# Constants landed as bf16, one load semaphore per weight, and the routing of sequences 1 to 3 batched in the fill of a routed-attention block

### What does this kernel compute?

```python
xn = _layernorm(x)                                  # x: 32 sequences x 256 tokens x 128
# attention: 16 heads of 64, 4 key/value heads, 4 nodes per head, each token joins 2 of them
logits = (x @ wr).reshape(B, N, H, K_NODES)
tk_vals, tk_idx = top_k(logits, 2); tk_w = softmax(tk_vals)
member = one_hot(tk_idx, 4).sum(-2) > 0
pos = cumsum(member, axis=2) - member               # rotary position: rank among the node's tokens
for n in range(4):
    qr, kr = q * cos[pos_n] + rot(q) * sin[pos_n], k * cos[pos_n] + rot(k) * sin[pos_n]
    scores = where(causal & member_n, qr @ kr.T * 64 ** -0.5, -1e9)
    outs[n] = softmax(scores) @ v
y = (tk_w[..., None] * take_along_axis(outs, tk_idx)).sum(nodes) @ wo
# the second branch: a small network of 16 relu units on each of 64 features
g = (relu((xn @ Win + bin_)[..., None] * W1 + b1) * W2).sum(-1) + b2
out = x + y + g @ Wout + bout
```

### What does the change do?

The small constants are packed as bf16 pairs and land in their final tiles; the masks are broadcast where they are read. Each weight has its own semaphore, x of sequences 1 to 3 is loaded behind wk, the frequencies and wq, and wr and Win are loaded by ScalarE's queue. The scale of the scores moves from wq to wk. The per-sequence tiles `xn`, `xnT`, `lg`, `mem`, `slot`, `sel`, `wslot` hold all four sequences; sequences 1 to 3 are normalised, transposed and routed as one batch (g = 1). All five lists of steps have a new order.

```diff
 # SyncE, loads
-                for n, seqs in enumerate((slice(0, 1), slice(1, B))):
-                    sp.dma_start(x_res[:, seqs], x_tok[:, seqs]).then_inc(x_in[n], 16)
-                sp.dma_start(ident, consts[:, C_ID:C_BEFORE]).then_inc(consts_in, 16)
-                sp.dma_start(start_only[:, 0:C_FREQ - C_BEFORE], consts[:, C_BEFORE:C_FREQ]).then_inc(consts_in, 16)
-                sp.dma_start(freq_in, consts[0:PARTS * 2 * NH, C_FREQ:C_COLS]).then_inc(consts_in, 16)
+                sp.dma_start(x_res[:, 0:1], x_tok[:, 0:1]).then_inc(x_in[0], 16)
+                sp.dma_start(ident, consts[:, C_ID:C_SMALL]).then_inc(ident_in, 16)
+                sp.dma_start(small_bf[:, :].bitcast(fp32), consts[:, C_SMALL:C_FREQ]).then_inc(small_in, 16)
+                sp.dma_start(wk_in, wk).then_inc(wk_landed, 16)
+                sp.dma_start(freqs_bf[:, :].bitcast(fp32), consts[0:PARTS * 2 * NH, C_FREQ:C_MASK]).then_inc(freqs_in, 16)
+                sp.dma_start(wq_sb[:, :], wq).then_inc(wq_landed, 16)
+                sp.dma_start(x_res[:, 1:B], x_tok[:, 1:B]).then_inc(x_in[1], 16)
+                sp.dma_start(wv_sb[:, :], wv).then_inc(wv_landed, 16)
+                sp.dma_start(masks_bf[:, :].bitcast(fp32), consts[:, C_MASK:C_COLS]).then_inc(masks_in, 16)
 # TensorE
-            def transpose_x(nb, par):
-                    pe.wait_ge(consts_in, 48)
+            def transpose_x(part):
+                seqs, to = (((0,), p_misc), ((1, 2), p_pt), ((3,), score_banks[3]))[part]
+                    pe.wait_ge(ident_in, 16)
 # ScalarE: keep_consts and keep_masks are gone
+            def load_gates():
+                act.dma_start(wr_sb[:, :], wr).then_inc(wr_in, 16)
...
-                act.wait_ge(qkv_in, 16 * 3)
+                    act.wait_ge(wk_landed, 16)
...
-                fn(wq_sb[:, :], wq_sb[:, :], ACT.Copy, scale=SCALE).then_inc(weights_made, 1)
 # VectorE
-            def route(nb, par, stage):
+            def route(g, stage):
+                at, n = ((0, NB * NH), (NB * NH, A - NB * NH))[g]
+                own = slice(at, at + n)
...
-            norm(0, 0)
-            moments(1)
-            deviations(1)
-            route(0, 0, 0)
...
-            norm(1, 1)
+            norm(0)
+            route(0, 0)
+            moments(1)
+            route(0, 1)
+            deviations(1)
+            norm(1)
+            norm(2)
+            route(0, 2)
+            norm(3)
+            route(0, 3)
...
+            route(1, 0)
+            split_gate_weights()
+            route(1, 1)
+            route(1, 2)
+            route(1, 3)
+            fractions(0, 0, 0, score_banks[0], first_wholes[0])
+            route(1, 4)
...
+            route(1, 8)
+            fraction_pair()
+            route(1, 14)
+            route(1, 15)
+            multiply_q(0, 0)
```

More of the change, by code:

```diff
@@ L29 @@
 RING = 4
+A = B * NB * NH
 PARTS = 3
@@ L42, in shape_constants, with pack @@
     c[:, C_ID:C_ID + 128] = row == col
-    c[:, C_BEFORE:C_BEFORE + 128] = row < col
+    def pack(at, values):
+        top = (np.ascontiguousarray(values, np.float32).view(np.uint32) >> 16).astype(np.uint16)
+        c[:len(values), at:at + values.shape[1] // 2] = np.ascontiguousarray(top).view(np.uint32).view(np.float32)
     within = row % HALF
[L45 to L48, removed]
+    pack(C_SMALL, np.concatenate([row == col, row < col], axis=1).astype(np.float32))
+    rows = np.concatenate([col == within, col == within + HALF], axis=1).astype(np.float32)
+    low = np.where(within < col, np.float32(-BIG), np.float32(0.0))
+    high = np.where(within < col[:, 0:HALF], np.float32(-BIG), np.float32(0.0))
+    pack(C_MASK, np.concatenate([rows, low, high], axis=1))
     freq = 1.0 / 10000.0 ** (np.arange(0, D, 2, dtype=np.float64) / D)
     left = (freq / (2 * np.pi)).astype(np.float32)
+    table = np.zeros((PARTS * 2 * NH, 2, NG * 128), np.float32)
+    of_pair = np.zeros((PARTS * 2 * NH, 2, 2, 2, F), np.float32)
     for part in range(PARTS):
@@ L55, in shape_constants @@
             for h in range(NH):
-                at = C_FREQ + NG * 128 * s + 128 * (h // GH) + F * (h % GH)
-                c[2 * NH * part + NH * s + h, at:at + F] = piece
+                at = 128 * (h // GH) + F * (h % GH)
+                table[2 * NH * part + NH * s + h, s, at:at + F] = piece
+            for h in range(2):
+                of_pair[2 * NH * part + NH * s + h, s, h, :] = piece
+    pack(C_FREQ, np.concatenate([table.reshape(PARTS * 2 * NH, -1), of_pair.reshape(PARTS * 2 * NH, -1)], axis=1))
     return c
@@ L224, in wait, with batch, turned @@
                 eng.wait_ge(s, value)
+        def batch(b):
+            return 1 if b == 0 else 2
+        def turned(b):
+            return (1, 2, 2, 3)[b]
         def first(b):
@@ L388, in _, with logits, gate @@
             mm = nc.tensor.matmul
-            def transpose_x(nb, par):
-                if first(nb):
-                    pe.wait_ge(consts_in, 48)
[L394 to L399, removed]
-                last.then_inc(xnT_mm, 1)
-            def logits(nb, par):
+            def transpose_x(part):
+                seqs, to = (((0,), p_misc), ((1, 2), p_pt), ((3,), score_banks[3]))[part]
+                if part == 0:
+                    pe.wait_ge(ident_in, 16)
+                pe.wait_ge(xn_made, seqs[-1] + 1)
+                for n, b in enumerate(seqs):
+                    for blk in range(NB):
+                        at = N * n + 128 * blk
+                        last = nc.tensor.transpose(to[:, at:at + 128], xn[:, b, blk, :], ident)
+                last.then_inc(xnT_mm, 1)
+            def logits(g):
+                seqs, to = ((range(0, 1), p_misc), (range(1, B), p_pt))[g]
+                pe.wait_ge(wr_in, 16)
+                pe.wait_ge(xnT_made, turned(seqs[-1]))
+                for n, b in enumerate(seqs):
+                    for blk in range(NB):
+                        at = 128 * n + 64 * blk
+                        last = mm(to[:, at:at + 64], xnT[:, b, 128 * blk:128 * blk + 128], wr_sb[:, :], start=True, stop=True)
+                last.then_inc(logits_mm, 1)
+            def gate(nb):
                 if first(nb):
                     pe.wait_ge(gate_in, 16 * GATE_LOADS)
[L406 to L415, removed]
                     pe.wait_ge(code_made, 2)
@@ L418, in values @@
                     pe.wait_ge(frac_made, NG * (nb + 1))
+                mm(p_misc[:, 0:256], win_two[:, :, :].rearrange("p a m -> p (a m)"), xnT[:, nb], start=True, stop=True).then_inc(gate_mm, 1)
+            def values(nb, par):
+                if first(nb):
+                    pe.wait_ge(wv_landed, 16)
+                pe.wait_ge(sT_made, nb + 1)
                 for blk in range(NB):
-                    last = mm(p_misc[:, 256 * blk:256 * blk + 256], xnT[:, par, 128 * blk:128 * blk + 128],
+                    last = mm(p_misc[:, 256 * blk:256 * blk + 256], xnT[:, nb, 128 * blk:128 * blk + 128],
@@ L436, in codes, with positions @@
-            def codes(nb, par):
-                pe.wait_ge(slot_made, nb + 1)
-                pe.wait_ge(pos_sel, nb + 1)
+            def positions(g):
+                if g == 0:
+                    pe.wait_ge(small_in, 16)
+                    pe.wait_ge(ones_made, 1)
+                seqs, to = ((range(0, 1), p_misc), (range(1, B), p_pt))[g]
+                pe.wait_ge(mem_made, g + 1)
+                pe.wait_ge(logits_made, g + 1)
+                m = mem_bf[:, :, :].rearrange("p (n h) d -> p n (h d)", n=B * NB)
+                for n, b in enumerate(seqs):
+                    at = 128 * n
+                    mm(to[:, at:at + 64], before_bf, m[:, NB * b], start=True, stop=True)
+                    mm(to[:, at + 64:at + 128], ones_bf[:, :], m[:, NB * b], start=True, stop=False)
+                    last = mm(to[:, at + 64:at + 128], before_bf, m[:, NB * b + 1], start=False, stop=True)
+                last.then_inc(pos_mm, 1)
@@ L440, in codes @@
+            def codes(nb, par):
+                pe.wait_ge(slot_made, batch(nb))
+                if first(nb):
+                    pe.wait_ge(pos_sel, 1)
+                else:
+                    pe.wait_ge(v_made, nb)
+                wait(pe, out_read, nb - 2)
                 for s in range(2):
                     for blk in range(NB):
-                        at = 256 * s + 128 * blk
-                        last = nc.tensor.transpose(p_misc[0:64, at:at + 128], slot[:, s, NH * blk:NH * blk + NH, :].rearrange("p h d -> p (h d)"), ident)
+                        at, a = 256 * s + 128 * blk, NH * (NB * nb + blk)
+                        last = nc.tensor.transpose(p_misc[0:64, at:at + 128], slot[:, s, a:a + NH, :].rearrange("p h d -> p (h d)"), ident)
@@ L460, in turn @@
                     pe.wait_ge(posT_made, nb + 1)
+                if first(nb) and t == 0:
+                    pe.wait_ge(freqs_in, 16)
+                if first(nb) and t == 3:
+                    pe.wait_ge(xnT_made, 3)
```

(225 more changed lines are left out.)

1588 lines of the change are left out of this document (719 added, 869 removed).

### What did one profiled run look like?

One profiled execution on the slowest core, in us unless ns is written; L12 is line 12 of the kernel. 1 busy time (PEld: TensorE's weight loads), 2 busy tenths in 40 slices (PEclk: granted clock), 3 DMA queues, 4 the chain that ended last, 5 costly groups with the idle time before them and its releaser, 6 DMA issues.

```text
span 332.8 us, 7077 instructions; the slowest of 8 cores (329.3 to 332.8 us)
## 1 busy us (share of the span) xinstructions
PE 287.0 (86%) x2008; PEld 174.2 (52%) x2008; DVE 294.9 (89%) x751; ACT 284.3 (85%) x841; POOL 251.4 (76%) x285
## 2 busy tenths in 40 slices
PE   0357869998993999989999599999999999999974
PEld 0134435565651556645766256555576556565552
DVE  6569897998999899999699999989977999988972
ACT  1589966899996799999999479999999897988991
POOL 0002467899796699887999677999998999999850
PEclk9999878999997899999999979999999999999999
DMA  6520543233110532222320503222205223200000
GB/s 151 128 56 22 136 95 75 48 83 71 46 25 0 128 71 63 65 66 54 82 65 5 122 9 82 66 67 66 66 4 130 67 64 82 66 7 7 12 1 16
DMA packets 11975, 20.54 MB, mean 62 GB/s; under 512 B 3776, under 2 KB 7360, under 8 KB 11936
## 3 DMA queue, kind: packets, MB, share of 16 engines
q1 hardware_dynamic: 11936, 20.09, 26.0%
HBM read 2.78 MB, written 0.52 MB: 10 GB/s over the span
## 4 chain that ended last, share of the span: by engine, by line
PE 37%; DVE 22%; POOL 14%; issue 13%; ACT 9%; DMA 2%; POOLq 0%; SPq 0%; DVEq 0%; ACTq 0%
PE p_sum L511 7%; PE p_alt L511 6%; POOL scaled L2323 5%; PE p_qk L480 4%; PE p_pt L532 3%; POOL rot L245 3%; PE p_pt L543 3%; POOL prod_k L235 3%; DVE merged L1607 3%; DVE prod_q L1595 3%; DVE neg_max L1615 3%; PE p_misc L558 3%; DMA x_res<-in_L_attn_x_dram 2%; PE p_qk L490 2%; DVE wslot L1557 2%
## 5 line engine op out<-in xcount | busy, mean ns | idle before, releaser
L2323 POOL TENSOR_SCALAR scaled<-exp,recip,wslot 128x128 f32<-128x128 f32 (+1 forms) x128 | 63.3, 506 | 31.8 <-DVE recip L1623 27.7
L235 POOL TENSOR_TENSOR prod_k<-kept_k,pair_cs 128x1024 f32<-128x1024 f32 x30 | 71.2, 2372 | 2.0 <-POOL rot L245 2.0
L245 POOL TENSOR_TENSOR rot<-prod_q 128x512 f32<-128x512 f32 x32 | 42.6, 1332 | 33.1 <-DVE prod_q L1595 33.0
L511 PE MATMUL p_alt<-rot 64*128 64x512 f32 (+1 forms) x256 | 55.6, 534 | 5.8 <-DVE merged L1607 5.7
L1615 DVE TENSOR_REDUCE neg_max<-merged 128x4 f32<-128x1024 f32 x64 | 59.6, 944 | 0.5
L511 PE MATMUL p_sum<-rot 64*128 64x512 f32 (+1 forms) x256 | 56.3, 538 | 0.5 <-DVE merged L1607 0.3
L1595 DVE TENSOR_TENSOR prod_q<-p_qk,pair_cs 128x1024 f32<-128x1024 f32 x32 | 38.9, 1215 | 2.5 <-issue 1.6
L245 POOL TENSOR_TENSOR rot<-prod_k 128x512 f32<-128x512 f32 x31 | 39.5, 1275 | 0.4
L1037 ACT ACTIVATE p_exp<-merged,neg_max 128x256 f32<-128x256 f32 x64 | 30.6, 478 | 9.8 <-DVE probs L1645 6.1
L1607 DVE TENSOR_TENSOR merged<-p_sum,later 128x512 f32<-128x512 f32 x48 | 32.8, 683 | 3.3 <-ACT later L1021 2.6
L532 PE MATMUL p_pt<-ident,probs 128*128 128x128 f32 x192 | 33.2, 282 | 2.7 <-DVE yT L1587 1.4
(11 more groups left out here) (183 smaller groups left out, 672.1 us busy)
## 6 DMA issues: line engine op xcount, KB each, us to landing
pair_cs<-cs SPq DMA_DIRECT2D x124, 128.0 KB, 2.3
pair_code<-code SPq DMA_DIRECT2D x64, 8.0 KB
wq_sb<-in_L_attn_wq_dram SPq DMA_DIRECT2D x1, 512.0 KB, 5.2
wo_sb<-in_L_attn_wo_dram SPq DMA_DIRECT2D x1, 512.0 KB, 5.2
out_dram<-x_res SPq DMA_DIRECT2D x4, 128.0 KB, 1.8
x_res<-in_L_attn_x_dram SPq DMA_DIRECT2D x1, 384.0 KB, 7.6
pair_cs<-shape_constants SPq DMA_DIRECT2D x1, 384.0 KB, 8.1
hT<-shape_constants SPq DMA_DIRECT2D x1, 288.0 KB, 6.3
```

The lines of the kernel that those rows point to most:

```text
L235: tt(prod_k[:, :, :].rearrange("p c (s i) -> p c s i", s=2), kept_k[:, kv % 2].rearrange("p c (o i) -> p c o i", o=1).broadcast_to([128, 2 ...
L245: tt(rot[:, hp % 4, what], parts[:, 0], parts[:, 1], mybir.AluOpType.add).then_inc(rot_made, 1)
L511: mm(spots(h, n), rot[rows(h), r, 0, q:q + 128], keys(rot[rows(h), r, 1]), start=(n == 0), stop=False)
L2323: ts(scaled[:, r, cols], exp0[:, r, cols], recip0[:, r, n:n + 1], wslot[:, par, n, g, 0:1], ALU.mult, ALU.mult).then_inc(scaled_made, 1)
```

### How long did it take before?

| | |
|---|---|
| median of 3 runs | 336.19 us (335.47 to 338.81) |
| the profiled execution's own time | 334.63 us |
| its span on the slowest core, core 7 | 332.8 us |
| spans of the 8 cores | 329.3 to 332.8 us, granted clock 0.969 to 0.984 |
| PE busy | 287.0 us (86%), 2008 matmuls |
| DVE busy | 294.9 us (89%), 751 instructions |
| ACT busy | 284.3 us (85%) |
| POOL busy | 251.4 us (76%) |
| chain that ended last | PE 37%, DVE 22%, POOL 14%, issue 13%, ACT 9%, DMA 2% |

### What was predicted before the run?

Once scores run, PE and DVE were taken to share the bound. From 336.2 us, 11 for the main part and 1.5 for the fill came off, giving 323.7; predicted 324 us, range 313 to 334.

### Did it help?

The kernel now needs 5.2% less time.

The change takes the kernel from 335.83 us (median of 4 runs, 334.2 to 338.81) to 318.86 us (317.94 to 319.61). The ratio is 0.948, 95% interval 0.941 to 0.956, so 17 us less. The profiled execution took 318.61 us and its slowest core, core 2, spans 316.8 us, 16.0 less than before.

The account below looks back on a forecast made before the run.

Parts of the forecast that it names:

- Main part, forecast -11 us: Once scores run, moving most routing of sequences 1 to 3 into the fill would save 11 us between 50 and 200 us.
- the later rate as the ceiling: Between 50 and 200 us, 976 matmuls at the later 7.31 per us would take 133.5 us, saving at most 16.5.
- two thirds: Share of the 16.5 us counted, 11 us, as DVE is over 90% busy and the best stretch held some routing too.
- about a third of the instructions: Routing of sequences 1 to 3 would run in the fill as one batch of this size, where GpSimd is idle.
- Fill, forecast -1.5 us: In the fill, between 1 us lost and 3 us won, counted as 1.5 us won.
- some 5 were forecast: In the fill, routing could start some 5 us before its 15.04 us, the first transpose no longer awaiting the last constants.
- 3 to 4: In the fill, x of the other sequences would land 3 to 4 us later, behind wk, the frequencies and wq.
- the prediction counted 8: In the fill, the batch would put some 8 us of DVE work ahead of the first rotated q.

### Why was the prediction right in direction and size, and wrong in its terms?

**The main cause.** In the kernel before, small VectorE routing steps of sequences 1 to 3, with both inputs in SBUF, stood in the main part (from the first merge of scores to the last) and waited for GpSimd's long tensor_tensors. 13 of them held DVE 16.9 us on core 7, PE then waited for merges, up to 5.5 us at once, and its granted clock fell to 0.50 in that pause. One run replaced these steps by reduces of a spare tile, with the same order, waits, signals and numbers of outputs. It took 317.8 us instead of 334.8 (ratio 0.947, 0.942 to 0.952): the whole gain of the change, without the change. With the steps left out altogether the kernel took 318.4 us against 336.1, no less in ratio. So the change wins because it takes the 13 stretched steps down to two, by moving most of the routing to where GpSimd is idle; fewer routing instructions by themselves are worth nothing measurable. How much of the gain is the waiting itself and how much the clock that fell with it was not separated.

The Trainium skill, SBUF — State Buffer, "Who interferes with whom", says "A DVE instruction with two SBUF inputs contends with a GpSimd instruction that reads SBUF", the later one waiting for the earlier. The trace agrees: 13 routing steps were held 16.9 us before, and a scalar_tensor_tensor in the place of one of them took 4191 ns like the tensor_tensor's 4170. It also shows GpSimd as the one that waits (last section).

The time in parts, from the starts of the merges (us); the fifth merge of before starts at 52.3 us and the 52nd at 200.1, so the column between them is its stretch from 50 to 200 us:

| kernel, core | to the first merge | first to fifth | fifth to 52nd | 52nd to last | rest |
|---|---|---|---|---|---|
| before, 7 | 39.2 | 13.1 | 147.8 | 117.6 | 15.1 |
| after, 2 | 44.6 | 10.7 | 130.8 | 116.0 | 14.6 |
| before, two-input steps replaced, 2 | 39.1 | 10.0 | 134.6 | 117.5 | 15.1 |
| after, batch left out, 0 | 42.5 | 10.9 | 130.6 | 115.9 | 14.6 |

**Main part, forecast -11 us: right mechanism, too small.** The prediction had seen that one step took 224 ns in the fill and up to 4170 ns beside GpSimd, and that PE passed 624 matmuls from 100 to 200 us where it passed 731 from 200 to 300. It took the later rate as the ceiling, 16.5 us from 50 to 200 us, and then counted two thirds of that, because DVE was over 90% busy in every stretch. The two thirds are the term that was mis-sized: that stretch gave 17.0 us, the whole ceiling and a little more, and the waits alone gave 13.2 there. DVE's busy share held the waits, as the profile books an instruction that waits for GpSimd as busy; and it is no bound, as DVE at 93.9% with harmless steps let PE pass 730 matmuls from 100 to 200 us. The sum also had no term for the stretches outside: 2.4 us came before the fifth merge, where three steps had been held, and 1.6 us behind the 52nd. Of the 20.9 us in all, the waits alone explain 16.4, by the kernel with its two-input steps replaced. The other 4.5 came with the rest of the change, which also starts the first merge 5.4 us later.

**The instruction count.** The prediction named "about a third of the instructions" beside the idle GpSimd as if both counted. Only the second did.

**Fill, forecast -1.5 us: wrong sign.** The first merge came 5.4 us later. The first transpose moved from 10.92 to 8.18 us and routing from 15.04 to 10.84, 4.2 us where some 5 were forecast. The x of the other sequences landed at 11.08 us instead of 8.80, 2.3 us later and not 3 to 4, and nothing waited for it: their moments started at 11.26 us, straight behind the first routing stage, where the new list has them. But moments, deviations and three sequences' normalisation stand between the routing stages of sequence 0, which then ends 2 us later than before. From its positions at 22.4 us to the first product of q at 36.2 us stand 10.5 us of batch on DVE, where the prediction counted 8, and on ScalarE relus of the gate branch and other steps ahead of the table that q waits for. The two overlap, and this the prediction did not weigh: without the batch's DVE steps the kernel after took 316.8 us and its first scores came only 2.3 us earlier, with q now waiting 2.08 us for ScalarE. So the batch cost about 2.1 us of time.

**Constants and semaphores.** Alone, with the lists otherwise as before, they gave a ratio of 1.0045 (1.0008 to 1.0082). The prediction gave them most of the 5 us of earlier routing; that start is worth something only with the reordered ScalarE list, and even there the fill ended later.

So two errors of opposite sign, 9.9 us too little in the main part and 6.9 too much hope in the fill, cancelled in great part and left 318.9 us within the range about 324. That the total came so near is luck in these two terms; that the kernel would be faster by the end of the waits beside GpSimd is not. The ledger by runs is: 17.7 us for the routing taken out of the main part, about 2.1 back for the batch, and by difference 1.6 that the load side and the new order win together. The load side alone lost 1.5, so the order may be worth about 3 us; it was not run by itself, and how much of it could be had with an early fill stays open.

### What carries over to other kernels?

Before counting an engine as full, lay its short instructions beside GpSimd's: a VectorE step of 128x32 that takes 2 us where others of its shape take 0.2 is mostly a wait, and the busy share hides it. Give steps that must run beside GpSimd's two-input work an input in PSUM or a one-input form, or move them to a stretch where GpSimd is idle; here their own number and time were worth nothing measurable. And look at what a batch moved into the fill pushes back: here the work for the other sequences was cut into the first one's routing, and its positions came 2 us later although it had started 4.2 us earlier.

### What did the runs show of the hardware?

- A short VectorE step was held through several GpSimd instructions in a row: 4.17 us across four tensor_tensors (98.78 to 102.95 us). In other places it got in after one: at 185.67 us a step whose shortest took 211 ns took 2.39 us and ended with the one GpSimd instruction. Kernel before, core 7, VectorE, then GpSimd:

```profile
185.67 2.39 DVE L1527 TENSOR_TENSOR mem<-mem,sel 128x32 f32<-128x32 f32 x1
187.98 1.30 DVE L1528 TENSOR_TENSOR mem<-mem,sel 128x32 f32<-128x32 f32 x1
```

```profile
185.64 2.35 POOL L235 TENSOR_TENSOR prod_k<-kept_k,pair_cs 128x1024 f32<-128x1024 f32 x1
187.95 1.26 POOL L245 TENSOR_TENSOR rot<-prod_q 128x512 f32<-128x512 f32 x1
```

- GpSimd's tensor_scalar, which reads SBUF too, contends with such steps as well, and whichever comes later waits. In the kernel before with the load side of the change alone (core 7), the first of the two normalisation steps at 86.01 us, whose inputs `x_res` and `rstd` lie in SBUF, took 594 ns where its shortest took 330, and ended 0.14 us after GpSimd's tensor_scalar. Together with the second it took 0.86 us, against 0.61 in the fill. VectorE, then GpSimd:

```profile
86.01 0.86 DVE L1494 SCALAR_TENSOR_TENSOR xn<-x_res,mean,rstd 128x128 f32<-128x128 f32 x2
```

```profile
85.48 0.99 POOL L2324 TENSOR_SCALAR scaled<-exp,recip,wslot 128x128 f32<-128x128 f32 x2
```

- The other way round, GpSimd was held. In the kernel before (core 7) 61 of its 64 tensor_scalars of 128x128 took 438 to 467 ns, and the other three, 548, 647 and 662 ns, each began while a VectorE step with two SBUF inputs was running. The one of 647 ns, at 183.80 us, started behind a first step of VectorE (183.68) and beside two more, which took no longer than in the fill:

```profile
183.81 0.21 DVE L1522 TENSOR_TENSOR mem<-sel 128x32 f32<-128x32 f32 x1
183.93 0.27 DVE L1523 TENSOR_TENSOR mem<-sel 128x64 f32<-128x64 f32 x1
```

```profile
183.80 1.18 POOL L2323 TENSOR_SCALAR scaled<-exp,recip,wslot 128x128 f32<-128x128 f32 x2 [0.88 <-DVE recip L1623]
```

- A VectorE tensor_reduce from SBUF was never held: 86 of them started inside GpSimd tensor_tensors in the kernel with no two-input steps (core 2), 0.64 us over their shortest in all.
